# A decoder layer on one core: one set of turned tiles, heads copied by two engines, a single test of the sums, and a gate over three groups

**Profile.** One profiled execution on the slowest core, in us unless ns is written; L12 is line 12 of the kernel. 1 busy time (PEld: TensorE's weight loads), 2 busy tenths in 40 slices (PEclk: granted clock), 3 DMA queues, 4 the chain that ended last, 5 costly groups with the idle time before them and its releaser, 6 DMA issues.

```text
span 613.6 us, 15380 instructions
## 1 busy us (share of the span) xinstructions
PE 574.7 (94%) x5618; PEld 337.0 (55%) x5618; DVE 460.6 (75%) x907; ACT 359.6 (59%) x469; POOL 266.6 (43%) x196
## 2 busy tenths in 40 slices
PE   5899998979999999999999989999999999988798
PEld 5785355434444444444444448457756679832486
DVE  3666624969999999999999945897897764478742
ACT  1663665979999999999999943233132332132100
POOL 4343663656666666666666654144144321000100
PEclk7999999998999999999999989999999999599999
DMA  9702555344444444444444002000000000000022
GB/s 235 226 19 77 181 167 200 103 143 145 144 144 144 142 145 142 143 144 140 144 143 141 22 4 73 0 1 0 1 2 1 0 2 0 1 1 0 2 69 69
DMA packets 30096, 53.07 MB, mean 86 GB/s; under 512 B 5900, under 2 KB 19004, under 8 KB 30060
## 3 DMA queue, kind: packets, MB, share of 16 engines
q1 hardware_dynamic: 28752, 52.36, 27.3%
q10 hardware_dynamic: 1308, 0.25, 0.4%
HBM read 43.88 MB, written 8.72 MB: 86 GB/s over the span
## 4 chain that ended last, share of the span: by engine, by line
PE 54%; issue 16%; DVE 15%; SPq 5%; DMA 4%; ACT 2%; POOL 2%; DVEq 1%; POOLq 1%; ACTq 0%
PE ps L963 13%; PE ps L981 10%; PE ps L1079 6%; PE ps L1091 6%; DVE ring L1275 5%; SPq L436 5%; PE ps L938 5%; PE ps L1117 5%; PE ps L812 2%; DMA side<-d_line 2%; PE ps L990 2%; DMA big<-in_L_xattn_w_k_dram 1%; DVE xn L1183 1%; PE ps L918 1%; DVE st L1162 1%
## 5 line engine op out<-in xcount | busy, mean ns | idle before, releaser
L1275 DVE TENSOR_TENSOR ring<-ps,side 128x1024 f32<-128x1024 f32 x192 | 224.4, 1217 | 31.8 <-PE ps L963 24.4
L763 ACT ACTIVATE ring<-ring 128x1024 f32<-128x1024 f32 x192 | 191.5, 1068 | 7.1 <-DVE ring L1275 6.3
L576 POOL TENSOR_TENSOR ring<-ring,lnT 128x1024 f32<-128x1024 f32 x64 | 153.5, 2398 | 93.7 <-ACT ring L758 87.2
L963 PE MATMUL ps<-side 97*32 97x512 bf16 x2048 | 138.9, 383 | 10.2 <-DVE ring L1275 7.8
L981 PE MATMUL ps<-ring,v_st 128*32 128x256 f32 x2048 | 134.3, 381 | 0.4 <-ACT ring L763 0.3
L981 PEld LDWEIGHTS ps<-ring,v_st 128*32 128x32 f32 x2048 | 60.4, 110 | 54.6 <-issue 9.4
L963 PEld LDWEIGHTS ps<-side 97*32 97x32 bf16 x2048 | 44.2, 96 | 81.9 <-DVE ring L1275 36.5
L758 ACT ACTIVATE ring<-ps 128x1024 f32<-128x1024 f32 x64 | 65.9, 1030 | 2.6 <-PE ps L963 2.5
L633 POOL TENSOR_TENSOR ring<-ring,x_s 128x1024 f32<-128x1024 f32 x16 | 30.4, 1902 | 78.1 <-DVE x_s L1339 78.1
L788 ACT ACTIVATE ring<-ring 128x1024 f32<-128x1024 f32 x16 | 16.9, 1057 | 76.9 <-DVE ring L1368 76.9
L1091 PE MATMUL ps<-xvw,ring 128*128 128x256 f32 x256 | 57.9, 380 | 0.6 <-ACT ring L673 0.6
(11 more groups left out here) (207 smaller groups left out, 697.0 us busy)
## 6 DMA issues: line engine op xcount, KB each, us to landing
side<-d_line SPq DMA_DIRECT2D x16, 832.0 KB, 11.5
lnT<-d_eline SPq DMA_DIRECT2D x16, 576.0 KB, 12.2
d_k<-side SPq DMA_DIRECT2D x8, 384.0 KB, 2.5
d_q<-ring SPq DMA_DIRECT2D x8, 384.0 KB, 2.6
side<-d_q SPq DMA_DIRECT2D x32, 96.0 KB
side<-d_k SPq DMA_DIRECT2D x32, 96.0 KB
xt<-in_x_dram SPq DMA_DIRECT2D x4, 512.0 KB, 13.1
side<-d_q SPq DMA_DIRECT2D x32, 64.0 KB
```

Of the source, the lines that this page charges most:

```text
L576: pool.tensor_tensor(r_, r_, eslab[:, u // 2, jt * P:jt * P + S], ALU.mult).then_inc(factor_done, 1)
L763: act.activation(r_, r_, ACT.Exp).then_inc(exp_done, 1)
L963: last = pe.matmul(ps[32 * c:32 * c + 32, 2 * slot_of[gi] + q, :], st_k[0:STACK, u, jt * P + 32 * c:jt * P + 32 * c + 32], st_q[0:STACK, u ...
L1275: dve.tensor_tensor(ring[:, g % TPB, :], ps[:, 2 * slot_of[g]:2 * slot_of[g] + 2, :].rearrange("p a b -> p (a b)"), slab[:, u // 2, at:at ...
```

**Timings so far.**

| what | before |
|---|---|
| median of 3 runs | 620.84 us |
| profiled execution, its own time | 615.34 us |
| its span | 613.6 us |
| PE busy | 574.7 us (94%) |
| DVE busy | 460.6 us (75%) |
| ACT busy | 359.6 us (59%) |
| POOL busy | 266.6 us (43%) |
| mean granted TensorE clock | 0.978 |

**Task.**

```python
x = x + attn(layernorm(x))      # 16 heads of 16; logits = q k^T * scale + pos_bias[h, |i - j|]; softmax; Wout
x = x + xattn(layernorm(x))     # 16 heads of 64 over 64 context rows; softmax; w_out, b_out
x = x + ffn(layernorm(x))
# ffn: gate_scores = softmax(x @ w_gate_w + w_gate_b); the 2 largest of 8 kept;
#      route = masked / (masked summed over the batch + 1e-6); per expert the 512 largest routes of 1024;
#      those rows: gelu(x W1 + b1) W2 + b2, added back at their positions
```

**Patch.**

- Prologue: `lnTr`, `anti` and their transposes and copies go. Keys and values are read out of `lnT`, the keys through a reversed access pattern, so that keys lie in another order; the rows of the turned heads follow (reversed reads of the heads, reversed PSUM rows). The last two layer norms are computed as one, the context values are copied by ScalarE, and 36 small matmuls are run behind the turning of the context.
- Loop: the slabs are issued ahead of the unit's stack; the exponential slabs lie in the buffer of `xn`. The heads of every second unit are copied by VectorE. The reciprocal of the sums is taken straight from PSUM into a history of all units (`inv_`), and one reduction over it behind the loop takes the place of the clamp and the running minimum.
- Gate: the logits of the first three groups are computed with the gate's weights held and the tokens streamed, then turned; the last group is as before. Small matmuls are put between them. The two largest are selected from the logits, ahead of the exponentials' sum.

```diff
@@ -118,15 +121,13 @@
         xa = sb("xa", [P, CC, B, HKV])
         xvw = sb("xvw", [P, B, NK, D])
         ident = sb("ident", [P, P])
-        anti = sb("anti", [P, P])
         ones = sb("ones", [P, P])
         bo_bc = sb("bo_bc", [P, D])
-        st = sb("st", [P, 4, 6])
-        mv = sb("mv", [P, 4, 2])
-        ln_s = sb("ln_s", [P, 4, 4])
+        st = sb("st", [P, 8, 6])
+        mv = sb("mv", [P, 8, 2])
+        ln_s = sb("ln_s", [P, 4, 8])
         rs = sb("rs", [P, 2, 4])
-        sums_ = sb("sums_", [P, 2, 4])
-        low = sb("low", [P, 2, 4])
+        inv_ = sb("inv_", [P, STEPS * UNITS + B, 8])
         head_s = sb("head_s", [H, 8])
         x_s = sb("x_s", [P, 2, 8, XH])
         m16 = sb("m16", [P, NT])
...
@@ -353,7 +353,12 @@
         def after(eng, name, key):
             eng.wait_ge(job_done, index[name, key] + 1)
 
-        lnr_at = [(g // 2) * S + 512 * (1 - g % 2) for g in range(4)]
+        def tokens(half, c, n):
+
+            if half:
+                return lnT[:, c, n * 512:(n + 1) * 512]
+            at = (n // 2) * S + 512 * (1 - n % 2)
+            return lnT[:, c, at:at + 512][:, ::-1]
 
 
 
...
@@ -461,6 +464,8 @@
                         sp.wait_ge(factor_done, it * FACTORS + FACTORS // UNITS * (u + 1))
                         sp.sem_inc(load_go, 1)
                         load_slab(eslab[:, u // 2, :], d_eline, it * 2 + 2 + u // 2, 0, ESLAB, eslab_in[u // 2])
+                    sp.wait_ge(qk_done, it * TILES + TPB * (u + 1))
+                    load_stack(it * 2 + 2 + u // 2, u)
 
             sp.wait_ge(general_known, 1)
             with sp.If(sp.value_load(general[0:1, 0:1], min_val=0, max_val=1) > 0):
...
@@ -677,12 +679,6 @@
                     if jobs[index[name, (g, c)]][2] == "act":
                         copy(name, (g, c), lnT[:, c, g * 512:(g + 1) * 512])
 
-            def both_ways(g):
-
-                turned_group("lnT", g)
-                for c in range(CC):
-                    copy("lnTr", (g, c), lnTr[:, c, lnr_at[g]:lnr_at[g] + 512])
-
             b_ = result(act, "ctxT", 0)
             act.activation(ctxT[0:KC, :, :].rearrange("p a b -> p (a b)"), b_[0:KC, 0:2 * P], ACT.Copy).then_inc(act_took, 1)
             act.wait_ge(const_ready, 2)
@@ -699,19 +695,28 @@
             for n in range(3):
                 copy("wT", n, wT_f[:, n * 512:(n + 1) * 512])
             copy("woT", 0, woT[:, :, :].rearrange("p a b -> p (a b)"))
-            both_ways(0)
-            both_ways(1)
+            turned_group("lnT", 0)
+            act.wait_ge(const_ready, 5)
+            for n in range(2):
+                b_ = result(act, "vT", n)
+                for hl in range(2):
+                    rows = slice(64 * hl, 64 * hl + 64)
+                    for b in range(B):
+                        ins = act.activation(vbd[rows, b * NK + 4 * n:b * NK + 4 * n + 4, 64 * hl:64 * hl + 64],
+                                             b_[rows, :].rearrange("p (k c) -> p k c", k=4)[:, :, b * KV:(b + 1) * KV],
+                                             ACT.Copy)
+                        ins.then_inc(act_took if hl and b else act_step, 1)
+            turned_group("lnT", 1)
             wqT_f = wqT.rearrange("p a b -> p (a b)")
             for n in range(4):
                 copy("wqT", n, wqT_f[:, n * 512:(n + 1) * 512])
             xa_f = xa[:, :, :, :].rearrange("p c b n -> p (c b n)")
             for n in range(8):
-                if n == 4:
-                    both_ways(2)
-                    taken(act, index["line", 0])
-                    act.activation(eline_sb, line_sb, ACT.Exp).then_inc(act_step, 1)
                 copy("xa", n, xa_f[:, n * 512:(n + 1) * 512])
-            both_ways(3)
+            turned_group("lnT", 2)
+            turned_group("lnT", 3)
+            taken(act, index["line", 0])
+            act.activation(eline_sb, line_sb, ACT.Exp).then_inc(act_step, 1)
             act.wait_ge(const_ready, 7)
             act.dma_start(gw_sb[:, :, 0:E], gate_w.rearrange("(c p) e -> p c e", p=P)).then_inc(gate_in, 16)
 
...
@@ -747,7 +752,7 @@
 
 
             def heads(o):
-                return act.activation(o_sb[:, o, :], ps[:, 6 + o, 0:D], ACT.Copy).then_inc(heads_out, 1)
+                return act.activation(o_sb[:, o, :], ps[:, 6 + o, 0:D][:, ::-1], ACT.Copy).then_inc(heads_out, 1)
 
             with act.Fori(0, STEPS) as it:
                 for k in range(FACTORS):
@@ -761,7 +766,7 @@
                         act.wait_ge(add_done, it * ADDS + (first + 1 - factors_to(first)))
                         r_ = ring[:, first % TPB, :]
                         act.activation(r_, r_, ACT.Exp).then_inc(exp_done, 1)
-                    if k % 2 == 0:
+                    if k % 4 == 0:
                         u = g // TPB
                         act.wait_ge(pv_done, it * TILES + TPB * (u + 1))
                         heads((u - 1) % 2)
...
+            def keep_warm(b_, n):
+
+                for _ in range(n):
+                    pe.matmul(b_[:, 0:2 * P], ident_b[:, 0:P], ident_b, start=True, stop=True, skip_group_check=True)
 
             def turn4(name, key, ins_):
 
@@ -812,16 +827,15 @@
                     last = pe.transpose(b_[0:src.shape[1], at:at + P], src, m[:, :])
                 end(last)
 
-            def turn_half(name, kind, g, m, c, back=False):
+            def turn_half(name, kind, g, m, c):
 
                 i_ = ln_order.index((kind, g))
                 pe.wait_ge(ln_done, i_ + 1)
-                turn4(name, (g, c), [(xn[:, i_ % 2, i, c * P:(c + 1) * P], m, (3 - i if back else i) * P)
-                                     for i in range(4)])
-
-            def turn_norm(name, kind, g, m, back=False):
+                turn4(name, (g, c), [(xn[:, i_ % 2, i, c * P:(c + 1) * P], m, i * P) for i in range(4)])
+
+            def turn_norm(name, kind, g, m):
                 for c in range(CC):
-                    turn_half(name, kind, g, m, c, back)
+                    turn_half(name, kind, g, m, c)
 
             def turn_by_tile(name, kind, g):
 
...
@@ -874,28 +887,26 @@
                 turn4("wT", n, [(w_nat[:, (4 * n + i) % 6, ((4 * n + i) // 6) * P:((4 * n + i) // 6 + 1) * P], ident, i * P)
                                 for i in range(4)])
             turn4("woT", 0, [(wo_nat[:, i % 2, (i // 2) * P:(i // 2 + 1) * P], ident, i * P) for i in range(4)])
-            pe.wait_ge(const_ready, 4)
-            turn_half("lnT", "norm1", 0, ident, 0)
-            taken(pe, index["ceff", 0])
-            end(pe.matmul(job(pe, "bias", 0)[0:H, 0:RES], ceff, ramp, start=True, stop=True))
-            turn_half("lnT", "norm1", 0, ident, 1)
-            turn_half("lnTr", "norm1", 0, anti, 0, back=True)
-            taken(pe, index["bias", 0])
-            end(pe.transpose(job(pe, "biasT", 0)[:, 0:H], bias_h, ident[0:H, 0:H]))
-            turn_half("lnTr", "norm1", 0, anti, 1, back=True)
+            turn_norm("lnT", "norm1", 0, ident)
             pe.wait_ge(wv_in, 16)
             cross_weights(wv_nat, "vT", 0)
             cross_weights(wv_nat, "vT", 1)
+            pe.wait_ge(const_ready, 4)
+            taken(pe, index["ceff", 0])
+            end(pe.matmul(job(pe, "bias", 0)[0:H, 0:RES], ceff, ramp, start=True, stop=True))
             turn_norm("lnT", "norm1", 1, ident)
-            turn_norm("lnTr", "norm1", 1, anti, back=True)
             pe.wait_ge(wq_in, 16)
             for n in range(4):
                 turn4("wqT", n, [(wq_nat[:, i % 2, (2 * n + i // 2) * P:(2 * n + i // 2 + 1) * P], ident, i * P)
                                  for i in range(4)])
+            taken(pe, index["bias", 0])
+            end(pe.transpose(job(pe, "biasT", 0)[:, 0:H], bias_h, ident[0:H, 0:H]))
             taken(pe, index["wqT", 3])
             taken(pe, index["kT", 1])
-            for n in range(4):
+            for n in range(8):
                 cross_keys(n)
+            turn_norm("lnT", "norm1", 2, ident)
+            turn_norm("lnT", "norm1", 3, ident)
 
             pe.wait_ge(const_ready, 6)
             taken(pe, index["biasT", 0])
@@ -904,12 +915,6 @@
                 last = pe.matmul(b_[32 * n:32 * n + 32, :], biasT, onehot[:, n * 512:(n + 1) * 512],
                                  start=True, stop=True, skip_group_check=True)
             end(last)
-            turn_norm("lnT", "norm1", 2, ident)
-            turn_norm("lnTr", "norm1", 2, anti, back=True)
-            for n in range(4, 8):
-                cross_keys(n)
-            turn_norm("lnT", "norm1", 3, ident)
-            turn_norm("lnTr", "norm1", 3, anti, back=True)
             taken(pe, index["vT", 1])
             pe.wait_ge(xwo_in, 16)
             for n in range(8):
...
@@ -933,10 +937,9 @@
 
             for i, (half, n, e) in enumerate(proj_order):
                 b_ = job(pe, "proj", (half, n, e))
-                src = lnTr if half else lnT
                 for c in range(CC):
```

(142 more changed lines are left out.)

86 lines of the change are left out of this document (33 added, 53 removed).

**Predicted.** It took TensorE to bound the prologue, PE, DVE and ACT to be nearly full in the loop, and the gate to run at low clock. 3.7 + 4.5 - 0.5 + 4.9 = 12.6 us saved gave 608 us, range 600 to 616 us.

**Effect.** The kernel now needs 2.7% less time.

The kernel takes 602.85 us after the change (median of 4 runs, 600.12 to 603.95) against 619.0 us before it in the same comparison: 0.973 of the time, with a 95% interval of 0.968 to 0.979, so 16 us less. The profiled execution took 600.12 us, with a span of 598.4 us.

What follows compares the result with a forecast made beforehand.

Steps and rivals of the forecast that it cites:

- the lighter engines: Loop: VectorE lighter by 2.5 us and its waits, ScalarE by 6.1 us; taken as 4.5 us saved.
- the test behind the loop: Behind the loop: the test reduces 34 times as many values with one more operation; 0.5 us lost.
- the prologue: Ahead of the loop: 32 transposes (4.4 us of TensorE) go, so the loop starts 3.7 us earlier.
- the step that failed: Loop: lighter VectorE and ScalarE save 4.5 us.
- the row: Loop profile: TensorE idles 7.9 us in 200 us ahead of the scores, 6.7 us of it for VectorE's addition.
- The ceiling: Loop: TensorE's 7.9 us of idle time ahead of the scores limits the whole loop's gain to about 8 us.
- The gate: Dense gate: three groups done early, the last kept warm, about 4 us; reordered selection 0.9 us; 4.9 us saved.
- the reordered selection: Dense gate: the selection no longer waits for the exponential; 0.9 us saved.
- The rival: Key projections (14.4 us) double as TensorE reads reversed operands at half rate: 625 us; slower by over 1%: 0.07.

**Why the time came within the range, and which step failed.**

The main cause of the outcome is one that the prediction gave nothing: inside the loop the bias slabs (the tiles that VectorE adds to the scores, and their exponentials, by which GpSimd multiplies) are issued ahead of a unit's queries and keys instead of behind them. With that alone in the kernel before, the time falls from 618.68 to 612.13 us, 6.5 us; with that alone undone in the kernel after, it rises from 602.85 to 610.77 us, 7.9 us. Nothing else that was run moves as much of the 16 us.

That the time lies inside the forecast range of 600 to 616 us is in part luck: the sum lacked this term of 6.5 us, and its terms for the lighter engines (with the test behind the loop) and for the prologue were together about 3 us too high.

- **The loop, the step that failed.** The prediction took 4.5 us for the lighter VectorE and ScalarE, and had no term for the order of the transfers inside the loop; of transfers it named only those ahead of the loop, which keep their order. The lighter work is worth 1.9 us, the larger test behind the loop included: with the clamp, the running minimum and all head copies put back, and the new order kept, the kernel took 604.79 us. And with the old order the lighter engines get next to nothing: the loop is then 258.4 us in the trace, against 255.9 us before the change, and VectorE waits 10.4 us for slabs and GpSimd 21.6 us (6.1 and 6.6 us before). A queue that only just kept up with steps of 31.6 us, with 11.7 us in the whole loop in which SyncE waited for scores, did not feed shorter ones.
- **How the row was misread.** TensorE's idle time ahead of the scores, 6.7 us of it behind VectorE's addition, was taken as a sign that the addition was too slow. But 3.14 us of it is a single wait at the end of the first step, for an addition that had itself waited 4.36 us for a slab. That wait stood in the trace before, one link further back.
- **The ceiling.** The prediction allowed about 8 us for the whole loop from TensorE's 7.9 us of idle time in 200 us; over the whole kernel the idle time ahead of the scores is 10.2 us by the page before. The loop gained 6.0 us in the first pair of traces, and 4.9 us by the mean of three; by the medians it is the 6.5 us of the order and the 1.9 us of the engines, 8.4 us together. What holds a step now is open. Loading a sixth less for each stack brought it from 31.45 to 31.27 us, a drop no larger than what traces of the same loop differ by (31.37 and 31.64 us); steps of 31.2 us recur in several kernels, and SyncE no longer waits for scores anywhere in the loop after.
- **The prologue.** Forecast 3.7 us, from 4.4 us of transposes taken out. The two profiled executions show 4.5 us, but five traces of the new prologue and two of the old put it at about 3.0 us. The prediction called this stretch a chain of TensorE's work with hardly a wait, but it waits for weights: 4.63 us for the context's key weights in the trace before, and 0.83 to 2.45 us for the value weights in the five traces after. Its end moves by 4 us between executions, with that wait and with TensorE's granted clock behind it (1.00 from 20 to 25 us in the earliest, 0.50 in the latest). The Trainium skill, page "TensorE: Matmul & The Clock Gate", section "What's actually happening" in its Part 1, calls the slow clock the default, which activity releases. The trace agrees: behind a wait of 2.43 us for weights the granted clock was 0.50.
- **The gate.** Forecast 4.9 us, measured 5.3 in the first pair of traces: 22.4 us became 17.1 (another trace of the old gate has 21.6). The mechanism was as told: low clock before (0.50 in the stretch of 525 to 530 us), full clock after (1.00 from 510 to 520 us), three groups out of the way early. Without the small matmuls the gate took 18.8 us, so the clock is 1.6 us of it, and the reordered selection 0.85 us, where 0.9 was forecast. What the early groups alone are worth was not run.
- **The test behind the loop.** Forecast 0.5 us lost, measured 0.3: from the last head copy to the first residual addition 13.54 us instead of 13.24.
- **The rival.** The prediction's way to a slower kernel was that TensorE reads a reversed operand at half its rate. It does not: the projections took 602 ns each, half of them reversed, as the forward ones did before (599 and 605 ns). The prediction named the keys; the kernel reverses the queries, which are as many matmuls. Nor does a reversed read slow ScalarE's copies of heads: 366 ns, against 382 before.

The sum was 12.6 us. By the runs it is about 6.5 for the order, 1.9 for the lighter engines and the test together, 4.4 to 5.3 for the gate and 3.0 for the prologue: 15.8 to 16.7 us, where 16.15 was measured. The terms come from traces and from medians, and the order's share is 4.4 us by the trace of the loop; how the rest of its 6.5 us is spread over executions stays open.

**What to carry to other kernels.**

When an engine waits for another's result, ask the next question before pricing the work of that other: was it busy, or did it wait too, and for what? A change of order among transfers on one queue deserves a term of its own, priced by when each is needed and how much stands ahead of it; here it outweighed what was saved on the engines inside the loop, 6.5 us against 1.9 us. And before engines are made lighter, see whether their feed has room: behind a queue that only just kept up, the saved time came back here as a wait.

**What the runs showed of the hardware.**

- **Issuing a transfer takes longer behind large ones on the same queue.** The three loads of keys took 1.90 us to issue ahead of the loop, with little on the way, and 6.01 us behind two slabs and another three loads. This holds in the whole loop of the kernel after: 4.8 to 6.6 us in the 15 stacks that followed slabs, 2.1 to 2.5 us in the 14 that did not. So SyncE's queue can hold an engine back by a chain of issues of which each row looks cheap:

```profile
86.22 1.90 SPq L441 DMA_DIRECT2D side<-d_k  x3
...
119.24 6.01 SPq L441 DMA_DIRECT2D side<-d_k  x3
```

The Trainium skill, page "DMA: Bandwidth & Descriptors", section "Queues, rings and completion order", says that on each DMA engine the descriptors of a ring are taken up in its order. The runs fit that: moved ahead of one stack in that queue, the slab was on time, and behind it the addition waited 4.36 us.

- **A short wait early on can cost more than itself.** In traces of the same prologue, waits of 0.83 and 2.43 us for the same weights were followed by stretches with a granted clock of 1.00 and 0.50, and the prologue's last store by 81.36 and 85.31 us. Three more traces, with waits of 1.92 to 2.45 us, lie between: 0.71 to 0.76, and 83.12 to 83.89 us.
- **Small matmuls put in front of a wait may only move it.** With 36 of them the products behind ran at full speed (a granted clock of 1.00 from 10 to 15 us), and TensorE then waited for the next weights, those of the values; without them it did not wait for these. The difference, 1.7 us between medians, is within the spread of either kernel.
